# A recommendation kernel: low one-hots at the end of ScalarE's slot, and high one-hots made for two steps at once in eight buffers

### Which function is being tuned?

```python
B, L = 2048, 200                 # rows, history positions; three features, tables of 1000 x 32
user_emb = table_user[user[:, 0]]
item_emb = concat([table_i1[item[:, 0]], table_i2[item[:, 1]], table_i3[item[:, 2]]])        # (B, 96)
ub = concat([table_i1[his[:, :, 0]], table_i2[his[:, :, 1]], table_i3[his[:, :, 2]]], 2)     # (B, L, 96)
mask = his[:, :, 0] == 0
att_in = concat([q, ub, q - ub, q * ub], -1)          # q: item_emb for each position
h = att_in @ w_att1.T + b_att1
score = where(mask, 0.0, (h @ w_att2.T + b_att2)[..., 0])
browse = einsum('bl,ble->be', score, ub)
x = dice(concat([item_emb, browse, user_emb]) @ w1.T + b1)
x = dice(x @ w2.T + b2)                               # dice normalises over the batch
out = sigmoid(x @ w3.T + b3)[:, 0]
```

### What does the change do?

ScalarE's `onehot_low` moves from the start to the end of its slot, behind the task, the copy of the sums, `lo_rows` and the copy of `acc`. VectorE makes the high one-hots of two steps in one instruction, in odd steps only, for the steps three and four ahead. The ring has eight buffers, used in turn; `lo_rows` and the transposes go three steps ahead. The waits are changed to match.

```diff
-    RING = 6
+    RING = 8
...
-            return n % 5 if n < STEPS - 1 else RING - 1
-
-        def sums_before(k, n):
-
-            return 2 * k - (8 if 5 <= n < STEPS - 1 else 10 if n < 5 else 2 * STEPS - 2)
-
-        def ring_used(k, n):
-
-            return not isinstance(k, int) or sums_before(k, n) > 0
+            return n % RING
+
+        def ring_used(k):
+
+            return not isinstance(k, int) or k >= RING
...
-        AHEAD = 2
+        AHEAD = 3
...
-                await_ge(hi_ready, k + 1)
+                await_ge(hi_ready, t * (STEPS // 2) + n // 2 + 1)
...
                         if kind == 1:
-                            act.wait_ge(hi_ready, (t - 1) * STEPS + 8 * hb + 8)
+                            act.wait_ge(hi_ready, (t - 1) * (STEPS // 2) + 4 * hb + 4)
...
-                if ring_used(k, n):
-                    act.wait_ge(wsum_full, sums_before(k, n))
+                if ring_used(k):
+                    act.wait_ge(wsum_full, 2 * (k - RING) + 2)
...
             def slot(t, s, odd, last=False):
                 here = tasks_of(t)
-                onehot_low(t, s)
...
                     split_copy(r, stage, SPLIT_DONE * (t + 1) + (3 * r + stage + 1), 1 - odd)
+                onehot_low(t, s)
...
-                if ring_used(k, n):
-                    dve.wait_ge(wsum_full, sums_before(k, n))
-                dve.tensor_tensor(onehot_hi[0:POS, ring_slot(n), :, HB:].rearrange("p g (j v d) -> p g j v d", j=NF, d=2),
-                                  digits[:, hb, g0:g0 + PER, :, :].unsqueeze(3)
-                                  .to_broadcast([POS, PER, NF, HI // 2, 2]),
+                if ring_used(k):
+                    dve.wait_ge(wsum_full, 2 * (k + 1 - RING) + 2)
+                dve.tensor_tensor(onehot_hi[0:POS, ring_slot(n):ring_slot(n) + 2, :, HB:]
+                                  .rearrange("p s g (j v d) -> p (s g) j v d", j=NF, d=2),
+                                  digits[:, hb, g0:g0 + 2 * PER, :, :].unsqueeze(3)
+                                  .to_broadcast([POS, 2 * PER, NF, HI // 2, 2]),
                                   iota_hi[:, :].rearrange("p (v d) -> p v d", d=2).unsqueeze(1).unsqueeze(1)
-                                  .to_broadcast([POS, PER, NF, HI // 2, 2]),
+                                  .to_broadcast([POS, 2 * PER, NF, HI // 2, 2]),
                                   ALU.is_equal).then_inc(hi_ready, 1)
...
             def step(t, n, last=False):
                 pick(t, 2 * n)
-                if n + AHEAD < STEPS:
+                if n % 2 == 1 and n + AHEAD < STEPS:
                     onehot_high(t, n + AHEAD)
-                elif not last:
+                elif n % 2 == 1 and not last:
                     onehot_high(t + 1, n + AHEAD - STEPS)
...
-            for n in range(AHEAD):
-                onehot_high(0, n)
+            onehot_high(0, 0)
+            onehot_high(0, 2)
```

### What does the profiler show before the change?

The page is one execution under the profiler, slowest core; times in us unless marked ns, Lnnn a source line. Parts: engine busy times, 40 slices in busy tenths (PEclk is TensorE's granted clock), DMA queues, the critical chain, the costliest instruction groups (busy, mean ns, idle before and its releaser), DMA issues.

```text
span 1564.1 us, 67116 instructions
## 1 busy us (share of the span) xinstructions
PE 1303.5 (83%) x27007; PEld 1205.9 (77%) x27007; DVE 1227.8 (78%) x1143; ACT 1043.1 (67%) x2017; POOL 1006.5 (64%) x1671
## 2 busy tenths in 40 slices
PE   5688979879798887989788897989889798988864
PEld 4577868778797876878788787878878797877861
DVE  6588868777878887887877887787788878889845
ACT  6676667766667775676767666676766767775427
POOL 3577657665767766676765766777576666767630
PEclk8899989989999999999989999999999999999976
DMA  3476666566556667666765666667666566766730
GB/s 54 104 143 131 127 117 131 124 131 135 120 127 145 127 131 125 134 135 113 137 137 128 146 127 123 126 147 126 131 144 130 130 125 141 128 129 155 142 69 1
DMA packets 517516, 194.46 MB, mean 124 GB/s; under 512 B 485445, under 2 KB 493237, under 8 KB 517245
## 3 DMA queue, kind: packets, MB, share of 16 engines
q1 hardware_dynamic: 499654, 162.61, 52.9%
q10 hardware_dynamic: 15448, 26.51, 6.8%
q0 software_dynamic: 2144, 1.36, 0.7%
HBM read 8.45 MB, written 1.44 MB: 6 GB/s over the span
## 4 chain that ended last, share of the span: by engine, by line
POOL 47%; issue 27%; PE 10%; ACT 5%; DVE 4%; DMA 3%; POOLq 2%; ACTq 1%; SPq 0%; DVEq 0%
POOL score L443 17%; POOL score L448 8%; POOL score_r L452 7%; POOL parts L456 4%; PE sel L548 3%; POOL parts L453 3%; POOL parts L449 3%; POOL item_rows L421 3%; PE wsum_ps L565 2%; DMA hiT<-onehot_hi 2%; POOL user_rows L429 2%; ACT scores_b L780 2%; PE misc L661 2%; DVE scaled_lo L1041 1%; DVE score_j L1029 1%
## 5 line engine op out<-in xcount | busy, mean ns | idle before, releaser
L883 ACT ACTIVATE onehot_lo<-sel,one 100x600 bf16<-100x600 f32 x512 | 389.0, 760 | 427.7 <-DVE score_j L1029 417.7
L443 POOL TENSOR_TENSOR score<-score_j 100x16 f32<-100x16 f32 x256 | 363.2, 1419 | 396.0 <-DVE score_j L1029 394.0
L548 PE MATMUL sel<-scoretab,hiT 128*128 128x75 bf16 x12288 | 543.6, 203 | 78.5 <-DMA hiT<-onehot_hi 65.6
L548 PEld LDWEIGHTS sel<-scoretab,hiT 128*128 128x128 bf16 x12288 | 509.8, 101 | 123.4 <-DMA hiT<-onehot_hi 70.7
L1029 DVE TENSOR_REDUCE score_j<-sel 100x24 f32<-100x600 f32 x512 | 398.0, 777 | 220.3 <-PE sel L548 217.4
L1041 DVE TENSOR_TENSOR scaled_lo<-onehot_lo,parts 100x3648 bf16<-100x3648 bf16 x256 | 526.3, 2056 | 15.1 <-POOL parts L456 10.4
L565 PE MATMUL wsum_ps<-scaled_lo,onehot_hi 100*128 100x75 bf16 x12288 | 528.3, 201 | 8.6 <-issue 4.4
L565 PEld LDWEIGHTS wsum_ps<-scaled_lo,onehot_hi 100*128 100x128 bf16 x12288 | 488.2, 100 | 15.4 <-issue 5.6
L1015 DVE TENSOR_TENSOR onehot_hi<-digits,iota_hi 100x1920 bf16<-100x1920 bf16 x256 | 297.8, 1164 | 59.1 <-PE wsum_ps L565 56.1
L780 ACT ACTIVATE scores_b<-acc 128x512 bf16<-128x512 f32 (+1 forms) x318 | 255.4, 803 | 35.3 <-issue 18.2
L773 ACT ACTIVATE wsum_ring<-wsum_ps 128x300 f32<-128x300 f32 x512 | 219.9, 430 | 17.1 <-PE wsum_ps L565 16.5
(11 more groups left out here) (173 smaller groups left out, 760.6 us busy)
## 6 DMA issues: line engine op xcount, KB each, us to landing
scoretab<-scores_b SPq DMA_DIRECT2D x384, 93.8 KB
weightsum<-wsum_ring ACTq DMA_DIRECT2D x128, 125.0 KB
weightsum<-wsum_ring ACTq DMA_DIRECT2D x64, 150.0 KB
raw<-in_r_rec_his_dram SPq DMA_DIRECT2D x32, 150.0 KB
hiT<-onehot_hi SPq DMA_TRANSPOSE x256, 4.0
x_rows<-x_tile SPq DMA_DIRECT2D x14, 100.0 KB
scores_b<-x_rows SPq DMA_DIRECT2D x1, 1400.0 KB
item_rows<-in_L_rec_table_i_dram,ids_now POOLq DMA_INDIRECT x51
```

What stands on the lines that cost most here:

```text
L443: pool.tensor_tensor(score_2[:, :], score_j[:, p2, :, 0], score_j[:, p2, :, 1], ALU.add).then_inc(parts_step, 1)
L548: mm = pe.matmul(sel[:, 2 * (s % 2) + q, (c % 4) * W:(c % 4 + 1) * W] .rearrange("p (j v) -> p j v", j=NF), hiT[0:HJ, s // 2 % 4, g * POSP ...
L883: act.activation(onehot_lo[:, n % 2, g0:g0 + 8, 0:W].rearrange("p (q c) u -> p q c u", q=2), sel[0:POS, 2 * (s % 2):2 * (s % 2) + 2, 0:4 * ...
```

### What were the times without the change?

| what | value |
|---|---|
| time, median of 3 (lowest to highest) | 1570.45 us (1567.71 to 1574.2) |
| profiled execution, own time / span | 1565.89 us / 1564.1 us |
| TensorE matmul busy | 1303.5 us, 83% |
| VectorE busy | 1227.8 us, 78% |
| ScalarE busy | 1043.1 us, 67% |
| GpSimd busy | 1006.5 us, 64% |
| granted TensorE clock, mean | 0.941 of full speed |

### What happened to the run time?

Faster: a run takes 5.2% less time than it did.

The changed kernel takes 1488.57 us (median of 4 runs, 1484.48 to 1490.38) against 1571.24 us before (median of 4 as well): a ratio of 0.9481, 95% interval 0.9443 to 0.9519, or 83 us less. The profiled execution has a span of 1482.7 us (1564.1 before) and a mean granted TensorE clock of 0.958 (0.941 before).

A forecast was written before the change was run, and what follows sets the result against it. The prediction took VectorE to bound odd steps (5.8 us) and TensorE even ones (4.94 us), a mean of about 5.35 us. Over 256 steps that saves 77 us: 1570 less 77 gives about 1495 us, range 1455 to 1550.

The forecast's parts named there:

- ScalarE stands 418 us before its low one-hots, and the copies of `acc` that TensorE waits for queue behind: ScalarE's queue: waits for VectorE's pick delay the copies of `acc`, costing TensorE 55.5 and 30.4 us over 1000 us.
- The waits for the transposes and for a free ring slot will go: TensorE's 37.4 us for transposes over 1000 us acted on by earlier high one-hots; VectorE's 56 us ring wait should go.
- Two high one-hots in one instruction save 20 us of VectorE's busy time: VectorE: 128 instructions of about 2.16 us in place of 256 of 1.16 us save some 20 us of busy time.
- VectorE sets what can be recovered: odd steps at its 5.8 us, even ones at TensorE's 4.94 us, 5.35 us on average, 77 us less: Steady steps: VectorE's lumped work bounds odd ones, TensorE even ones; 0.3 us less a step, 77 us over 256 steps.
- The low one-hot behind the rest of the slot may hold up the read of two slots later: ScalarE's late 0.76 us low one-hot delays reads; 0.1 us lost a step gives 1596 us; slower by over 0.5%: 0.07.
- TensorE's 4.94 us of a step: TensorE's busy time per steady step, 262 of 300 us before the change, taken as the length of even steps.

### Why was the prediction right, and where its reasons were not?

The main cause of the outcome is the place of ScalarE's low one-hot. That line moved alone takes the kernel from 1571 to 1483 us (ratio 0.9437, 0.9356 to 0.9518), as much as the whole change (0.9481, 0.9443 to 0.9519). The rest of the change without it takes 1614 us, 2.6% more than before.

The forecast was 1495 us, and 1488.57 us were measured: a miss of 6 us, which is partly luck, as the fourth point shows. In what follows, `acc` is the product that TensorE and ScalarE make in pieces for the next tile's scores, the transposes are the DMAs that turn the high one-hots into `hiT`, and the ring is the set of buffers of the high one-hots. Point by point:

- *ScalarE stands 418 us before its low one-hots, and the copies of `acc` that TensorE waits for queue behind.* This held. ScalarE's wait fell to 50 us (its wait before the copy of the sums grew from 17 to 193 us), and TensorE's waits for those copies from 121 to 62 us over the run. With the low one-hot in the middle of the slot the kernel took 1523 us, so more than half of the gain came already from the work ahead of the copy of `acc`.
- *The waits for the transposes and for a free ring slot will go.* They went, to none in the list and 0.0 us. But they were named as a source of gain, and they are worth little: with the larger ring and the longer lead alone the kernel took 1558 instead of 1570 us, and added to the low one-hot's move they took it from 1483 to 1466 us. The wait mostly moves elsewhere. With ring and lead alone, all 66 us of waits for the transposes went, while TensorE's waits for `item_now`, ScalarE's copy of a small task, rose from 5 to 42 us and those for the low one-hot came to 17 us. The low one-hot's move alone took 28 of the 66 us. From the kernel with only that move to the full change, 37.5 us of waits for transposes went, while the waits for the low one-hot rose from 23 to 37 us and those for the scaled one-hots from 4 to 21 us.
- *Two high one-hots in one instruction save 20 us of VectorE's busy time.* As a duration this held: 2.157 us against two of 1.155 us in the same kernel with single ones, 0.15 us less for a pair. The Trainium skill ("VectorE: DVE Perf Modes", the section on the TRN2 errata) puts the fixed term measured on a bf16 copy of VectorE at about 150 cycles, at 0.96 GHz an estimate of 0.16 us; the 0.15 us here agree. But the saving is not time of the kernel: with single one-hots in the changed kernel it took 1466 us, 22 us less than with pairs. The long instruction holds up the pick of the step's second slot and the scaling; TensorE's waits for the scaled one-hots were 21.1 us with pairs and 4.9 us without.
- *VectorE sets what can be recovered: odd steps at its 5.8 us, even ones at TensorE's 4.94 us, 5.35 us on average, 77 us less.* This step failed, though its number came out: 5.38 us a step, 77 us in the tiles. That agreement is luck. If the lumped odd steps had been the limit, single one-hots, 4.8 us of VectorE in every step, would have brought a step near TensorE's 4.94 us, over 100 us below the change. They brought 5.31 us (1274.7 us for 15 tiles) and 22 us. The 5.8 us were also too long: they add up four durations that each overlap the next by 0.08 us in the trace; back to back this work takes 5.44 us (lines below). Odd and even steps do differ after the change: from scaling to scaling, those with a double one-hot take 6.09 us and the others 4.68 us (mean of 88 and 89 between 400 and 1360 us). With single ones all take 5.34 us on average in the same stretch, so the unevenness hardly sets the mean. What keeps a step above TensorE's busy time of 4.8 us is, with pairs or without, mostly waits for ScalarE (over the run, with pairs first): for the low one-hot 37 and 39 us, for the copies of `acc` 62 and 59 us, and for `item_now` 15 and 19 us.
- *The low one-hot behind the rest of the slot may hold up the read of two slots later.* That wait did appear: 26.1 us in the middle 1000 us of the run, where it was 2.1 us before, and at most 1.4 us at a time. In the same stretch the copies of `acc` gave back 41 us and the transposes 37 us, so the net stays on the side of faster.

The odd step's work of VectorE after the change, from its first pick to the next step's first pick (start us, duration us, what):

```profile
410.50 0.78 DVE L1024 TENSOR_REDUCE score_j<-sel 100x24 f32<-100x600 f32 x1
411.20 2.16 DVE L1009 TENSOR_TENSOR onehot_hi<-digits,iota_hi 100x3840 bf16<-100x3840 bf16 x1
...
415.94 0.77 DVE L1024 TENSOR_REDUCE score_j<-sel 100x24 f32<-100x600 f32 x1
```

A part of the gain was not in the forecast at all, which held TensorE's 4.94 us of a step fixed. TensorE's busy time per step fell from 4.93 to 4.84 us, as its granted clock rose from 0.96 to 0.98 in the middle of the run. A low clock right behind a long wait can be seen in the kernel with all of the change but the low one-hot's move (windows: length, TensorE and the other engines busy, granted clock):

```profile
700.00:709.00 9.00, 7.05 (x186) 6.61 (x184) 8.96 (x8) 4.64 (x10) 8.11 (x12) 1.00 0.67 163
709.00:714.00 5.00, 0.75 (x21) 0.61 (x17) 4.29 (x4) 1.64 (x5) 4.48 (x9) 0.82 0.88 125
714.00:719.00 5.00, 5.00 (x71) 4.94 (x72) 1.22 (x2) 2.02 (x6) 0.69 (x4) 0.50 0.52 130
719.00:724.00 5.00, 5.00 (x112) 4.77 (x110) 4.38 (x4) 4.19 (x8) 1.89 (x1) 1.00 0.47 114
```

TensorE was busy 0.75 us of the 5 us from 709, mostly for one wait of 4.25 us for `item_now`, and in the next 5 us its clock was granted at 0.50, the lower of its two levels (1.2 GHz of 2.4). The 24 matmuls of one read took 1.72 us there (from 716.02) and 1.01 us at the full clock (from 720.20). The Trainium skill ("TensorE: Matmul & The Clock Gate", Part 1) describes these two levels as set by how busy TensorE has just been, and this trace agrees. So a kernel with fewer long waits can gain a second time.

What stays open is why the waits for the transposes shrink when only ScalarE's order changes. That ScalarE writes the first columns of the high one-hots earlier does not explain it alone: with the low one-hot in the middle of the slot these columns also come ahead of it, and the waits that the transposes' queue has for them fell from 166 us to 80 us, as they did with it at the end (84 us); yet TensorE's waits for the transposes stayed at 63.6 us there, against 37.5 us with it at the end.

### What carries over to other kernels?

In a queue that an engine works through in order, put the instruction whose input comes last behind the work whose inputs are there already; an engine with 418 us of waits ahead of one line is a place where one moved line can be worth 5.6%, as here. Fewer and longer instructions on a shared engine save their fixed part (0.15 us here) and cost the neighbours their turn (22 to 56 us over 128 of them here), so pair only what nobody is waiting behind. When a change has several parts, one run of each part alone is cheap: here one part held all of the gain, and leaving out another would have given 22 us more.

### What did the hardware show that was not expected?

Small operations of GpSimd can last as long as a VectorE instruction that runs beside them: `score_r`, a 100x16 operation, took 0.23 us while VectorE was in a pick from PSUM, and 2.18 us when it started just after the 2.15 us double one-hot had. Two lines of the timeline of the kernel with all of the change but the low one-hot's move:

```profile
704.91 2.15 DVE L1009 TENSOR_TENSOR onehot_hi<-digits,iota_hi 100x3840 bf16<-100x3840 bf16 x1
704.96 2.18 POOL L446 TENSOR_TENSOR score_r<-score,parts 100x16 f32<-100x16 f32 x1
```

The Trainium skill ("GPSIMD Engine Reference", section 1, Specifications) says that GpSimd shares its SBUF interfaces with VectorE and contends with VectorE instructions that read two SBUF inputs, and this agrees: the one-hot reads `digits` and `iota_hi`. GpSimd's share of the chain that ended last is 63% of the span after the change (47% before). That it is still not the limit is argued, not shown: VectorE waited for GpSimd only 22.3 us before its scalings over the run, but no run made GpSimd's part shorter.
